# A dynamic convolution and a Nyström attention on eight cores: a new order of the drain of the convolution, and an attention whose denominators come ahead of its numerators

## The edit

It has two parts. In the drain of the convolution all four engines get a new order, in which the statistics, landmarks and scores of the last pair of images come earlier; the pair's landmarks and scores are computed in the statistics bank (bank 6, `pS`), both images' scores in one go with one maximum for both, and the copies into QL and KL come behind the spread keys. In the attention, a chunk's denominators are computed ahead of its numerators, with semaphores of their own for the denominator bank; the transposes of the landmark maxima have a bank of their own and no turn in the two auxiliary banks; the residuals of the last chunk are turned ahead of the residual convolutions. In the last image ScalarE and GpSimd finish five chunks as in the other images, the last chunk goes through in two halves of 192 columns, and the last store has one chunk in place of two.

```diff
+        e_ps, e_var, e_rstd, e_xl, e_land, e_qk, e_kbd, e_sim, e_max = (
+            s("e_" + n) for n in ("ps", "var", "rstd", "xl", "land", "qk", "kbd", "sim", "max"))
+        e_exp, e_rc, e_xs = ([s(f"e_{n}{i}") for i in range(2)] for n in ("exp", "rc", "xs"))
         block = ph.enter_context(nc.Block())
...
+            def last_rounds():
+
+                t = B - 1
+                spread_keys(t - 3)
+                x1_half_1(t - 1)
+                x1_half_2(t - 1)
+                rstd(t)
+                p.memset(VP4[:, :, :, DH:DV], 1.0)
+                p.memset(g["VW"][:, NT * NH * DV:], 0.0)
+                spread_heads(p, QBDb, QL[:, 0:1, :], g["hmask"]).then_inc(d_qbd, 1)
+                wait(e_var, 1)
+                p.tensor_tensor(r2[:], v2[:], mhalf[:], ALU.pow).then_inc(e_rstd, 1)
+                normalise(t - 3)
+                spread_pair()
+                spread_keys(t - 2)
                 first = PAIR[0] - FIRST
                 p.tensor_scalar(QL[:, first:first + 2, :], qkp[:, 0], QSCALE / SEG, 1.0, ALU.mult, ALU.mult)
                 p.tensor_scalar(KL[:, first:first + 2, :], qkp[:, 1], 1.0 / SEG, 1.0, ALU.mult, ALU.mult)
-                for i in range(2):
-                    p.tensor_tensor(kbdp[:, i], qkp[:, 1, i:i + 1, :].to_broadcast([128, NH, LM]),
-                                    pmask[:].unsqueeze(2).to_broadcast([128, NH, LM]), ALU.mult).then_inc(e_kbd[i], 1)
-
-            def normalise_pair(i):
-
-                wait(e_rc[i], 1)
-                p.tensor_tensor(XALL[:, PAIR[i] % (2 * MINE), :].rearrange("p (a j) -> p a j", a=PAIRS), exp_[i],
-                                RC[:, PAIR[i], :].unsqueeze(2).to_broadcast([128, PAIRS, LM]), ALU.mult).then_inc(e_xs[i], 1)
-
...
+                normalise_pair(0)
                 normalise(t - 2)
-                halo(2)
-                normalise_pair(0)
-                halo(3)
                 normalise_pair(1)
                 halo(4)
...
@@ -538,35 +538,33 @@
                 t = B - 1
                 residual(t, 0)
-                column_max(t // 4 - 1)
                 residual(t, 1)
                 values_out(0)
-                statistics(t)
                 residual(t, 2)
                 residual(t, 3)
-                scale(t)
+                column_max(t // 4 - 1)
+                statistics(t)
                 last_sums(t)
-                score_max(t - 3)
                 landmark_sums(t - 1)
                 values_out(1)
+                score_max(t - 3)
+                scale(t)
+                statistics_pair()
+                scale_pair()
+                values_out(2)
                 softmax_factor(t - 3)
-                values_out(2)
-                statistics_pair()
                 values_out(3)
-                scale_pair()
+                score_max_pair()
                 score_max(t - 2)
                 landmark_max(0)
+                values_out(4)
+                softmax_factor_pair(0)
+                landmark_max(1)
                 softmax_factor(t - 2)
-                values_out(4)
-                landmark_max(1)
-                score_max_pair(0)
                 landmark_max(2)
-                score_max_pair(1)
-                softmax_factor_pair(0)
+                softmax_factor_pair(1)
                 values_out(5)
-                landmark_max(3, (0, 1))
-                softmax_factor_pair(1)
-                landmark_max(3, (2, 3))
+                landmark_max(3)
                 landmark_max(4)
                 landmark_max(5)
...
@@ -724,27 +722,27 @@
                 norm(0)
                 x1_mean_(t - 2)
                 norm(1)
+                projected("k", 0)
                 x1_square(t - 1)
-                projected("k", 0)
-                norm(2)
+                projected("k", 1)
                 x1_square(t)
-                projected("k", 1)
-                softmax_exp(t - 3)
                 x1_mean_(t)
                 x1_mean_(t - 1)
+                norm(2)
+                softmax_exp(t - 3)
+                landmarks_pair_out()
+                projected("k", 2)
                 landmarks_out(t - 2)
                 norm(3)
-                projected("k", 2)
                 projected("k", 3)
                 norm(4)
+                softmax_exp_pair(0)
+                projected("k", 4)
                 softmax_exp(t - 2)
-                projected("k", 4)
-                landmarks_pair_out()
                 norm(5)
+                softmax_exp_pair(1)
                 projected("q", 0)
                 projected("k", 5)
-                softmax_exp_pair(0)
-                softmax_exp_pair(1)
                 for c in range(1, NCH):
                     projected("q", c)
...
@@ -957,18 +955,18 @@
             def landmarks_pair():
                 pe.wait_ge(e_xl, 1)
-                pe.wait_ge(l_exp, B - 2)
                 x = xlp.rearrange("p i j -> p (i j)")
-                mm(pL[:, 0:2 * LM], wq, x, start=True, stop=True)
-                mm(pL[:, 2 * LM:4 * LM], wk, x, start=True, stop=True).then_inc(e_land, 1)
-
-            def scores_pair(i):
-
-                pe.wait_ge(e_kbd[i], 1)
-                for h in range(2):
-                    last = mm(PS[64 * h:64 * (h + 1), (7, 6)[i], 256:512], qkp[:, 0, i, :],
-                              kbdp[:, i, PAIRS * h:PAIRS * (h + 1), :].rearrange("p h j -> p (h j)"), start=True, stop=True)
-                last.then_inc(e_sim[i], 1)
+                mm(pS[:, 0:2 * LM], wq, x, start=True, stop=True)
+                mm(pS[:, 2 * LM:4 * LM], wk, x, start=True, stop=True).then_inc(e_land, 1)
+
+            def scores_pair():
+
+                pe.wait_ge(e_kbd, 2)
+                for i in range(2):
+                    for h in range(2):
+                        last = mm(pS[64 * h:64 * (h + 1), 256 * i:256 * (i + 1)], qkp[:, 0, i, :],
+                                  kbdp[:, i, PAIRS * h:PAIRS * (h + 1), :].rearrange("p h j -> p (h j)"), start=True, stop=True)
+                last.then_inc(e_sim, 1)
             def last_rounds():
...
@@ -977,30 +975,29 @@
                 pe.wait_ge(y_ready, 2 * B)
                 project("k", 0)
                 project("v", 0)
-                column_sums(t // 4 - 1)
                 group_stats(t)
                 out_half(t, 1)
+                column_sums(t // 4 - 1)
                 project("k", 1)
                 project("v", 1)
                 scores(t - 3)
+                group_stats_pair()
                 project("k", 2)
                 project("v", 2)
+                landmarks_pair()
                 landmarks(t - 2)
                 project("k", 3)
-                group_stats_pair()
                 project("v", 3)
+                scores_pair()
                 scores(t - 2)
                 landmark_max(0)
                 project("k", 4)
                 project("v", 4)
                 landmark_max(1)
-                landmarks_pair()
                 project("q", 0)
                 landmark_max(2)
                 project("k", 5)
-                scores_pair(0)
                 project("v", 5)
-                scores_pair(1)
                 landmark_max(3)
                 project("q", 1)
...
@@ -1394,7 +1393,7 @@
         own += [("m1t", NCH - 1)]
         for c in range(NCH):
             nxt += [("k", c), ("v", c), ("m3", c * PAIRS), ("q", c), ("m3", c * PAIRS + 1)]
-        nxt += [("res", h) for h in range(NH // 2)] + [("m3t", 0), ("m3t", 1)] + [("res", h) for h in range(NH // 2, NH)]
+        nxt += [("res", h) for h in range(NH // 2)] + [("res", h) for h in range(NH // 2, NH)]
         OWN = {u: n for n, u in enumerate(own)}
         NXT = {u: n for n, u in enumerate(nxt)}
...
@@ -1422,14 +1423,17 @@
         def _(sp):
             def store(b):
-                for first, stop in ((0, NCH),) if b + 1 < MINE else ((0, NCH - 2), (NCH - 2, NCH)):
-                    sp.wait_ge(fin, b * NCH + stop)
+                for first, stop in ((0, NCH),) if b + 1 < MINE else ((0, NCH - 2), (NCH - 2, NCH - 1), (NCH - 1, NCH)):
+                    if b + 1 == MINE and stop == NCH:
+                        sp.wait_ge(fin_tail, 2)
+                    else:
+                        sp.wait_ge(fin, b * NCH + stop)
                     cols = slice(CW * first, CW * stop)
                     sp.dma_start(out[b][:, cols], X1[:, b, cols]).then_inc(out_stored, 16)
...
@@ -1483,6 +1487,9 @@
                 if follows:
                     next_landmarks(b)
+                else:
+                    for c in range(NCH - 1):
+                        finish(b, c)
             images(pool, image)
...
@@ -1529,9 +1536,10 @@
             def normalise(b, c):
+                dve.wait_ge(den_ready, b * NCH + (c + 1))
+                v.reciprocal(rec[:], PS[:, DEN_BANK, 0:CW]).then_inc(den_free, 1)
+                v.drain()
                 dve.wait_ge(nd_ready, b * NCH + (c + 1))
-                v.reciprocal(rec[:], PS[:, DEN_BANK, 0:CW])
```

(144 more changed lines are left out.)

4 lines of the change are left out of this document (1 added, 3 removed).

## The computation

```python
x = x + L0_conv(gn(x))     # gn: 32 groups
x = x + L1_conv(gn(x))     # attention over n = 2304 tokens, h = 8 heads of d = 16, m = 64 landmarks

# L0_conv: 1x1 convolution to 32 channels, relu, a 3x3 convolution with weights made
# from each image's own means and maxima, and a 1x1 convolution back to 128 channels

# L1_conv, per image and head
q, k, v = split(seq @ w_qkv);  q = q * d ** -0.5
q_land, k_land = means of q and k over the n // m = 36 tokens of a landmark
attn1 = softmax(q @ k_land.T);  attn2 = softmax(q_land @ k_land.T);  attn3 = softmax(q_land @ k.T)
z = attn2.T / (max(col sums over the whole batch) * max(row sums over the whole batch))
for _ in range(6):
    xz = attn2 @ z
    z = 0.25 * z @ (13 * I - xz @ (15 * I - xz @ (7 * I - xz)))
out = attn1 @ z @ (attn3 @ v) + depthwise_conv33_over_tokens(v)
out = out @ w_out + b_out
```

## Baseline

| | |
|---|---|
| time, median of 3 runs (lowest to highest) | 729.48 us (728.62 to 746.54) |
| the profiled execution: its own time | 729.89 us |
| span of its cores, first to last instruction | 723.9 to 728.1 us |
| mean granted TensorE clock of its cores | 0.978 to 0.987 |
| busy share of the span, slowest core | TensorE 88%, VectorE 74%, ScalarE 73%, GpSimd 49% |
| reciprocal of the denominators (L1533) | 24 of 2558 ns, 61.4 us busy |

### Profiler output for the unedited kernel

How to read it: one execution, slowest core, us unless ns; L and a number is a source line. 1 busy time by engine, 2 the same in 40 slices (tenths; PEclk the granted TensorE clock), 3 DMA queues, 4 the chain that set the end, 5 groups by cost and what they waited for, 6 DMA issues and landing times. The chain is left out here.

```text
span 728.1 us, 18297 instructions; the slowest of 8 cores (723.9 to 728.1 us)
## 1 busy us (share of the span) xinstructions
PE 637.4 (88%) x7050; PEld 359.7 (49%) x7050; DVE 539.1 (74%) x1143; ACT 528.8 (73%) x1184; POOL 359.1 (49%) x336
## 2 busy tenths in 40 slices
PE   0899898999999999996989997999899989998974
PEld 0444444444444444444468886544554455445521
DVE  2598888888888888867748997587458745874476
ACT  3589999999999999987647996665575557564630
POOL 2388988888988888875504530122012301221000
PEclk9999999999999999998889999999999999999998
DMA  8433333263333323100000000000100010001001
GB/s 249 146 133 131 132 131 112 86 189 132 132 131 131 105 101 124 67 1 1 1 1 1 1 1 2 3 1 1 67 3 1 1 67 3 1 1 66 5 0 66
DMA packets 7942, 45.96 MB, mean 63 GB/s; under 512 B 688, under 2 KB 2736, under 8 KB 3376
## 3 DMA queue, kind: packets, MB, share of 16 engines
q1 hardware_dynamic: 7856, 44.79, 17.8%
HBM read 40.07 MB, written 4.72 MB: 62 GB/s over the span
## 5 line engine op out<-in xcount | busy, mean ns | idle before, releaser
L827 PE MATMUL PS<-c_FP,c_Wd 128*64 128x288 f32 x768 | 108.3, 417 | 0.7 <-ACT c_FP L647 0.7
L399 DVE SCALAR_TENSOR_TENSOR X<-PS,c_bias_o,XV 128x576 f32<-128x576 f32 x128 | 98.3, 803 | 2.0 <-PE PS L796 2.0
L270 POOL TENSOR_TENSOR c_hx<-XV 128x1152 f32<-128x1152 f32 x32 | 86.5, 2702 | 2.4 <-DVE c_wcs L438 2.1
L431 DVE TENSOR_REDUCE c_raw<-XV 128x3 f32<-128x768 f32 x96 | 87.0, 930 | 0.0
L1498 DVE TENSOR_REDUCE M<-PS 128x8 bf16<-128x512 f32 x72 | 46.4, 686 | 51.1 <-PE PS L1742 51.1
L814 PE MATMUL PS<-XV,c_wcs 128*32 128x384 f32 (+1 forms) x768 | 78.3, 498 | 1.0 <-ACT c_FP L647 0.2
L1533 DVE RECIPROCAL rec<-PS 128x384 f32<-128x384 f32 x24 | 61.4, 2558 | 22.8 <-PE PS L1815 22.8
L277 POOL TENSOR_TENSOR c_sum<-X 128x1152 f32<-128x1152 f32 x31 | 71.0, 2289 | 4.9 <-issue 4.6
L620 ACT ACTIVATE junk<-XV 128x2304 bf16<-128x2304 f32 x32 | 68.9, 2152 | 3.4 <-DMA XV<-in_x 2.1
L1609 ACT ACTIVATE E<-PS 128x768 f32<-128x768 f32 x48 | 38.9, 823 | 43.1 <-PE PS L1787 43.1
L827 PEld LDWEIGHTS PS<-c_FP,c_Wd 128*64 128x64 f32 x768 | 52.1, 137 | 35.4 <-ACT c_FP L647 3.4
(11 more groups left out here) (227 smaller groups left out, 1501.8 us busy)
## 6 DMA issues: line engine op xcount, KB each, us to landing
XV<-in_x SPq DMA_DIRECT2D x32, 1152.0 KB, 5.2
out<-X SPq DMA_DIRECT2D x3, 1152.0 KB, 4.3
out<-X SPq DMA_DIRECT2D x1, 768.0 KB, 3.2
c_T<-in_tables SPq DMA_DIRECT2D x1, 609.5 KB, 10.8
TM<-in_skew SPq DMA_DIRECT2D x1, 512.0 KB, 8.0
TNP<-in_skew SPq DMA_DIRECT2D x1, 384.0 KB, 10.2
out<-X SPq DMA_DIRECT2D x1, 384.0 KB, 2.3
K<-in_consts SPq DMA_DIRECT2D x1, 377.0 KB, 8.9
```

What stands on the lines that cost most here:

```text
L270: p.tensor_tensor(hx[:], X[:, u % XRING, 0:N // 2], X[:, u % XRING, N // 2:N], ALU.add).then_inc(x_half, 1)
L399: v.scalar_tensor_tensor(out_rows(X1[:, b % MINE, :], half, par), PS[:, O_BANK + par:O_BANK + par + 3:2, 0:YCOLS].rearrange("p h (i w) -> ...
L431: v.tensor_reduce(raw2[:, n % 2, KK * k:KK * (k + 1)], part, axis=AX.XY, op=ALU.max)
L827: last = mm(PS[64 * h:64 * (h + 1), Y_BANK + half, Y_COLS], Wd[:, m % 2, 64 * dx:64 * (dx + 1)], FP[:, i0:i0 + 2 * per - 1:2, dx:dx + WW], ...
```

## On the chip

Faster: a run takes 3.3% less time than it did.

The changed kernel takes 706.12 us (median of 4 runs, 705.82 to 717.23) beside 731.95 us for the kernel before (728.62 to 746.54); the ratio is 0.967, with a 95% interval of 0.9633 to 0.9706. One run of each kernel was in a slower state of the chip (717.23 and 746.54 us) and is left out of the ratio; the medians of the others are 705.95 and 729.48 us, 23.5 us apart. The prediction was 706.5 us. In the profiled execution the slowest core has a span of 704.0 us for 728.1.

A forecast was written before the change was run, and what follows sets the result against it. Each attention chunk was taken as one loop between VectorE and TensorE, 7.16 us from reciprocal to reciprocal. Savings of 9 + 4 + 8 + 2 = 23 us (chunks, image ends, last image, drain) gave 706.5 us, between 700 and 714.

The forecast's parts named there:

- The chunks of images with a follower: Attention, three images: denominators first starts the reciprocal up to 0.78 us earlier, 0.6 kept over five repeats each; 9 us.
- The end of an image: Own bank for turned maxima and residuals turned first end an image about 1.4 us earlier; 4 us for three.
- The two terms of the images: The 9 us from chunks and the 4 us from image ends, both in the three images with a follower.
- The last image: Last attention image: shorter loop, earlier start of the chunks, last chunk in halves and smaller store; together 8 us.
- an earlier start of the chunks: Last image: its chunks were to start earlier, saving about 2 us.
- The last chunk in halves: Last image: from reciprocal to end of last addition, 6.8 us falls to about 5.4, saving 1.4 us.
- the smaller last store: End of the last image: some tenths of a us saved on the smaller store.
- The drain: Convolution's drain: the pair's statistics matmul comes some 7 us earlier, but only 2 us is counted.
- The strongest way to the other side: New drain idles TensorE, costing 8 us, and chunks with a following image stay at 7.16 us: 725.5 us; no separate chance.
- figure of 732 us: Same adverse case, with the end of the images gaining nothing either: 732 us; no separate chance.

## Review

### Why the prediction was right, and which of its sizes were off

The kernel got 3.3% faster, and the main cause is the order of two groups of eight matmuls: with denominators ahead of numerators the reciprocal of 2.56 us starts without the numerators and runs beside them. With that order alone put back, the kernel took 720.75 us for 706.12, 14.6 of the 23.5 us that the change brought, in two places (by the median core): 2.24 us in each of three images (6.7 us) and 8.2 us in the last image. Of the 8.2 us some 1.0 (slowest core) is a stretch at a lower clock ahead of the last chunk's reciprocal in that run.

- *The chunks of images with a follower* (forecast: the reciprocal starts up to 0.78 us earlier, and 0.6 of it is kept, since the next chunk's scores and projections stand behind the numerators; together 9 us). The order works as forecast, the size and its reason do not: 0.45 us is kept, 6.71 us for 7.16, and five repeats in three images make 6.8 us. The reciprocal starts 0.91 us after the first of the two groups in place of 1.57, so 0.66 us earlier. But TensorE had stood still for only 0.45 us of a chunk, waiting for a maximum that VectorE takes behind the reciprocal. Now it waits for no other engine there (busy 26.60 of 26.83 us over four chunks), so that a chunk is as long as TensorE's own work in it, 6.71 us; the forecast's 0.6 us would have needed 6.56. With a reciprocal of half the length the chunk took the same 6.71 us. TensorE's matmuls stand in the trace in the order of its list: the turned residuals come behind numerators, scores, keys and values, and the sum on VectorE waits 0.27 us for them. That agrees with the Trainium skill, "PSUM — Partial Sum Buffer", section "Engine vs sequencer instructions", by which matmuls start and complete in program order.
- *The end of an image* (forecast: 1.4 us each, 4 us, from a bank of their own for the transposed landmark maxima and from residuals that are turned first). With the transposes back in the two auxiliary banks and the last residuals turned behind two heads, an image took 71.47 us for 69.77: 1.70 us each, 5.1 us. The two terms of the images were forecast at 13 us and measured, 73.66 us an image before and 69.77 after, at 11.7.
- *The last image* (forecast: 8 us; measured 8.2 by the median core). The total holds by luck, since its parts do not. In the two traces of the slowest cores the time from the first whole reciprocal to the start of the last chunk's fell from 25.76 to 18.82 us, 6.94 where the forecast had 4.5 for five repeats. One repeat before had taken 6.19 us, since numerators and denominators ran at a lower clock there (0.50 from 696 to 699 us, the lower level of 1.2 GHz; 1.51 and 1.54 us for 0.85 and 0.85); the forecast used the steady 4.89 us for all, and 4.0 us for the new loop, which took 3.76. The 2 us for an earlier start of the chunks were not there at all: the first reciprocal came 25.26 us after the image's first exponential for 24.55, 0.7 us later, again with slow matmuls ahead of it. The last chunk in halves gave 1.34 us, as forecast, and the smaller last store 0.4 us.
- *Whose merit the last image is.* The forecast put the shorter loop down to the finish off VectorE and to the early denominators together. They are not alike. With numerators first, but the finish still on ScalarE and GpSimd, chunks were 4.91 us apart, no better than before, and VectorE waited 1.05 us for each denominator: the finish of 0.61 us had fitted into that wait. With denominators first and the finish on VectorE they were 4.29 us apart, and the kernel took 708.66 us. So moving the finish is worth 2.5 us, and without the order it does not shorten the loop.
- *The drain* (forecast: 2 us, with the statistics of the last two images, the pair, some 7 us earlier). With the drain of before the kernel took 708.77 us, 2.65 more; the stretch itself lost 2.4 us. The pair's statistics came 8.0 us earlier, and little of that was kept, as forecast: the first landmark maxima of the first image stood 19.7 us after the first key projection for 19.8. The gain lies behind them: from there to the residual convolutions it takes 13.0 us for 15.3, with the pair's landmarks and scores, 1.6 us of TensorE's time there, no longer in between; the rest of the 2.3 us was not followed up.
- *The inverse* (forecast: nothing). In the kernel before, four cores, the slowest among them, had a granted clock of 0.83 on the mean from 370 to 390 us, where the inverse begins, and took 80.3 to 80.6 us for it; the other four, at 0.91 to 1.00, took 78.7 to 79.0. In the changed kernel seven cores had 1.00 and took 78.9 to 79.1. With the drain of before put back, 0.83 and over 80.5 us came back on four cores. So the new drain also spared the slowest core 1.5 us of the inverse; why the clock falls after the drain of before stays open.

The strongest way to the other side that the forecast named, a new drain that costs 8 us because TensorE waits for the pair's statistics, and chunks that stay at 7.16 us, did not happen. TensorE did wait 3.79 us for these statistics, but from the first key projection to the first landmark maxima its waits are 5.9 us in all, for 6.8 before, and the chunks left 7.16 us. The forecast's figure of 732 us for this way with no gain at the ends of images does not follow from its own terms: 729.5 + 8 - 8 is 729.5 us.

The point of 706.5 us, 0.4 us from the result, owes something to errors that cancel: 2 us too much for the chunks, 1 too little for the image ends, and nothing for the inverse. Between the slowest cores of the two traces, 24.1 us apart, the stages account for all of it: 2.4 us in the drain, 1.5 in the inverse, 11.7 in three images, 8.0 in the last one, and 0.5 at the first key projection, which in the kernel before alone lies between 327.98 and 331.33 us, depending on the core.

### What to carry to other kernels

Where one engine produces two results and a slow operation on another needs only one of them, give that one its own semaphore and compute it first; then look how long the producing engine still stands still in a repeat, since the gain ends when its own work fills the repeat: here at 0.45 us a chunk, whatever the reciprocal took. An operation taken off an engine pays only where that engine has no wait left for it to fill, so moves of this kind are to be judged after the reordering, not before. A sum of steady periods misses stretches at the lower clock: take the first and last repeats from their own rows.

### What the runs showed of the hardware that was not expected

A reciprocal of 128 x 384 float32 took 2.56 us and one of 128 x 192 took 1.35 us: halving it in the last chunk cost 0.13 us in all, and each column about 6.3 ns (1.21 us for 192), while the product of the same 384 columns took 0.56 us. TensorE's granted clock fell in the passage from attn3 to the chunks of the last image in both kernels, but at another place: in the changed kernel it was 0.74 on the mean from 672 to 677 us, behind waits of 0.81 and 0.28 us, and 0.50, the lower level of 1.2 GHz, from 675 to 677, and the scores and the denominators of the first chunks took 1.47 and 1.51 us for 0.93 and 0.85; in the kernel before it was 0.91 from 690 to 697 us and 0.84 from 697 to 704, with 0.50 from 696 to 699, behind a wait of 1.91 us. It also fell at the start of the inverse: from 370 to 390 us it was 0.83 on the mean on four of eight cores in the kernel before, and again in the changed kernel with the drain of before put back; in the changed kernel and four variants of it with the new drain, 40 cores in all, it was 0.91 on three cores and 1.00 on the others.
